# One array of weights per expert, two queues that fetch, and an earlier turning of tokens in a four-layer mixture network

**Profiler page.** One profiled execution on the slowest core, in us unless ns is written; L12 is line 12 of the kernel. 1 busy time (PEld: TensorE's weight loads), 2 busy tenths in 40 slices (PEclk: granted clock), 3 DMA queues, 4 the chain that ended last, 5 costly groups with the idle time before them and its releaser, 6 DMA issues. The chain is left out here.

```text
span 2387.6 us, 30014 instructions
## 1 busy us (share of the span) xinstructions
PE 1538.2 (64%) x10951; PEld 890.4 (37%) x10951; DVE 1097.0 (46%) x1630; ACT 801.5 (34%) x1391; POOL 723.3 (30%) x753
## 2 busy tenths in 40 slices
PE   6844486458772685278619825799999645387447
PEld 3522243224230243044204412477777422244224
DVE  6673443347760241066204303566666474353337
ACT  4421233124140343132214412366666422143113
POOL 3207300720117204510460072433332006400730
PEclk9977699679885798588759967899999868698769
DMA  5023523323011342110123310200000023432323
GB/s 148 1 92 105 172 98 103 90 90 131 19 48 34 106 108 62 38 31 17 51 78 89 100 39 22 60 1 2 1 2 2 2 74 108 161 122 84 108 82 124
DMA packets 101248, 167.47 MB, mean 70 GB/s; under 512 B 35656, under 2 KB 60424, under 8 KB 100456
## 3 DMA queue, kind: packets, MB, share of 16 engines
q1 hardware_dynamic: 80104, 125.61, 17.4%
q0 software_dynamic: 20992, 39.88, 5.3%
HBM read 139.46 MB, written 25.95 MB: 69 GB/s over the span
## 5 line engine op out<-in xcount | busy, mean ns | idle before, releaser
L1040 PE MATMUL ps<-tokens_high,w_high 64*128 64x512 f32 x768 | 187.6, 484 | 574.1 <-issue 235.4
L1040 PEld LDWEIGHTS ps<-tokens_high,w_high 64*128 64x128 f32 x768 | 79.6, 202 | 697.7 <-issue 283.1
L771 POOL DMA_INDIRECT sorted_board<-mx_by_laid,mx_by_rows x256 | 257.7, 1007 | 228.6 <-ACT mx_by_laid L681 151.8
L781 POOL DMA_INDIRECT mx_by_tokens<-out_board,mx_by_rows x256 | 250.3, 978 | 89.4 <-issue 76.8
L1416 ACT ACTIVATE mx_hidden<-ps,w_bias 128x1024 f32<-128x1024 f32 x128 | 133.8, 1118 | 372.4 <-remote 291.5
L1438 DVE SCALAR_TENSOR_TENSOR mx_gated<-ps,w_bias,mx_gates 128x512 f32<-128x512 f32 x64 | 48.1, 751 | 424.0 <-remote 273.9
L2456 DVE TENSOR_TENSOR c_near_weights<-c_near_hats 128x768 f32<-128x768 f32 x192 | 190.0, 1037 | 103.1 <-PE ps L2327 103.1
L1189 ACT ACTIVATE mx_hidden<-ps 128x1024 f32<-128x1024 f32 x128 | 130.9, 1026 | 305.7 <-remote 180.7
L1234 DVE TENSOR_TENSOR mx_hidden<-mx_hidden,mx_gates 128x1024 f32<-128x1024 f32 x128 | 156.3, 1222 | 154.4 <-ACT mx_hidden L1189 95.8
L1223 DVE TENSOR_TENSOR mx_hidden<-ps,mx_hidden 128x1024 f32<-128x1024 f32 (+1 forms) x128 | 123.1, 962 | 182.6 <-remote 158.7
L1040 PE MATMUL ps<-tokens_high,w_low 64*128 64x512 f32 x768 | 172.2, 428 | 26.6 <-issue 26.6
(11 more groups left out here) (278 smaller groups left out, 2444.0 us busy)
## 6 DMA issues: line engine op xcount, KB each, us to landing
mx_gates<-gate_board SPq DMA_DIRECT2D x128, 512.0 KB
mx_gates<-gate_board SPq DMA_DIRECT2D x128, 128.0 KB
mx_by_first<-in_f_first_of SPq DMA_DIRECT2D x96, 64.0 KB, 2.2
mx_by_tokens<-sorted_board POOLq DMA_DIRECT2D x8, 768.0 KB, 10.1
out_board<-mx_by_tokens POOLq DMA_DIRECT2D x8, 768.0 KB, 3.8
mx_by_second<-in_f_second_of SPq DMA_DIRECT2D x80, 65.0 KB, 2.0
mx_by_first<-in_f_first_of SPq DMA_DIRECT2D x80, 64.2 KB, 2.2
mx_by_tokens<-sorted_board POOLq DMA_DIRECT2D x8, 640.0 KB, 7.9
```

The costliest lines, as they stand in the source:

```text
L771: pool.indirect_dma_start(out=self.sorted_board, in_=self.laid[:, t // HALVES, half(t % HALVES)], in_offset=None, out_offset=bass.Indirect ...
L781: pool.indirect_dma_start(out=self.gathered[:, choice, t, :], out_offset=None, in_=self.out_board, in_offset=bass.IndirectOffsetOnAxis(ap= ...
L1040: last = pe.matmul(out[h], weights[w][half(h), w_own], tokens[t][half(h), t_own], start=(p == 0), stop=(p == 2))
```

**Old kernel.**

| | before |
|---|---|
| median of three runs | 2391.68 us (2378.3 to 2393.54) |
| the profiled execution's own time | 2389.38 us |
| its span | 2387.6 us |
| PE busy | 1538.2 us (64%) |
| DVE busy | 1097.0 us (46%) |
| ACT busy | 801.5 us (34%) |
| POOL busy | 723.3 us (30%) |
| sorted phase of layer 0, first start of the first layer's matmuls to last | 326.6 to 405.0 us |
| the same of layer 1 | 848.1 to 909.2 us |
| the same of layer 2 | 1300.8 to 1362.0 us |
| the same of layer 3 | 2122.6 to 2200.2 us |
| POOL idle before scatters until the turned tokens were kept, four layers | 151.8 us |

**Computes.**

```python
def _L0_ffn_ref(x, gate_w, gate_b, w1, w2, w3):          # layer 3 is alike
    ...
    top_probs, top_idx = jax.lax.top_k(probs, 2)
    top_probs = top_probs / jnp.sum(top_probs, axis=-1, keepdims=True)
    dispatch = jnp.sum(jax.nn.one_hot(top_idx, n_experts, dtype=x.dtype) * top_probs[..., None], axis=-2)
    h1 = jnp.einsum('bsd,edh->bseh', x, w1)
    h2 = jnp.einsum('bsd,edh->bseh', x, w2)
    hidden = jax.nn.silu(h1) * h2
    expert_out = jnp.einsum('bseh,eho->bseo', hidden, w3)
    return jnp.einsum('bseo,bse->bso', expert_out, dispatch)

def _L1_ffn_ref(x, Wg, bg, W1, b1, W2, b2):              # layer 2 is alike
    ...
    for e in range(E):
        h = jax.nn.gelu(xf @ W1[e] + b1[e], approximate=False)
        out = out + w_dense[:, e:e + 1] * (h @ W2[e] + b2[e])
    return out.reshape(B, L, D)
```

**Patch.**

- The weights of an expert are one DRAM array of 128 rows; the first layer's stand in it twice, once for each half of the partitions, so that either tile finds its own. A tile is one transfer instead of two.
- SyncE fetches the first tile of each turn and GpSimd the second. The ring has four turns instead of six.
- GpSimd fetches between its loads and its stores, and stores a quarter of the board when its turns are done, as before; the board is loaded in two parts instead of four.
- All of `lay` and its copies stand at the opening of the stage, behind the first steps' first layers and ahead of the first gates, instead of in steps 0 to 3.
- In GELU the second layer's bias is added by two VectorE instructions of 64 partitions, one for each tile.

```diff
-    RING, GROUPS = 6, 4
+    RING, LOADS, STORES = 4, 2, 4
...
-        self.first, self.second = sb("first", [P, self.RING, FW]), sb("second", [P, self.RING, 2, SW])
+        self.weights = sb("weights", [P, self.RING, 2, self.weights_of.shape[2]])
...
-    def fetch(self, sp, u):
+    def fetch(self, engine, u, a):
+        landed = self.s.weights[a][u % self.RING]
         if u == 0:
-            self.s.expert.wait(sp, 1)
+            self.s.expert.wait(engine, 1)
         if u >= self.RING:
-            self.s.out.wait(sp, u - self.RING + 1)
-        for a in range(2):
-            tile = a * self.TURNS + u
-            e = sp.value_load(self.expert[0:1, tile:tile + 1], min_val=0, max_val=self.E - 1)
-            landed = self.s.weights[u % self.RING].semaphore
-            sp.dma_start(self.first[half(a), u % self.RING, :],
-                         self.first_of[bass.ds(e, 1)].rearrange("e c n -> (e c) n")).then_inc(landed, 16)
-            sp.dma_start(self.second[:, u % self.RING, a, :],
-                         self.second_of[bass.ds(e, 1)].rearrange("e c n -> (e c) n")).then_inc(landed, 16)
+            self.s.out.wait(engine, u - self.RING + 1)
+        tile = a * self.TURNS + u
+        e = engine.value_load(self.expert[0:1, tile:tile + 1], min_val=0, max_val=self.E - 1)
+        engine.dma_start(self.weights[:, u % self.RING, a, :],
+                         self.weights_of[bass.ds(e, 1)].rearrange("e c n -> (e c) n")).then_inc(landed.semaphore, 16)
...
     def load(self, pool):
         self.s.scattered.wait(pool, 16 * 2 * self.NT)
-        for g in range(self.m.slots // self.GROUP):
-            pool.dma_start(self.own_group(g), self.group(self.sorted_board, g)).then_inc(self.s.loaded[g].semaphore, 16)
+        for g in range(self.LOADS):
+            pool.dma_start(self.own_group(g, self.LOADS), self.group(self.sorted_board, g, self.LOADS)).then_inc(
+                self.s.loaded[g].semaphore, 16)
+        for u in range(self.RING):
+            self.fetch(pool, u, 1)
 
     def store(self, pool):
-        for g in range(self.m.slots // self.GROUP):
-            self.s.turned.wait(pool, (g + 1) * (self.GROUP // 4))
-            pool.dma_start(self.group(self.out_board, g), self.own_group(g)).then_inc(self.s.stored.semaphore, 16)
+        turns = self.TURNS // self.STORES
+        g = 0
+        for u in range(self.RING, self.TURNS):
+            self.fetch(pool, u, 1)
+            if u - self.RING - 2 >= (g + 1) * turns:
+                self.store_group(pool, g)
+                g += 1
+        for g in range(g, self.STORES):
+            self.store_group(pool, g)
...
             if n == 0:
+                for unit in range(by.UNITS):
+                    small.free(pe, "lay", unit)
+                    by.lay(pe, unit, small.bank("lay", unit))
+                small.free(pe, "gates", 0)
                 gates.turn(pe, 0, small.bank("gates", 0))
...
-                  fetch_at=(14, 16, 18, 20, 22, 24), after=AFTER)
+                  fetch_at=(14, 16, 18, 20), after=AFTER)
```

More of the change, by code:

```diff
@@ L590, in serve @@
             if n in by_expert.fetch_at:
-                by_expert.fetch(sp, by_expert.fetch_at.index(n))
+                by_expert.fetch(sp, by_expert.fetch_at.index(n), 0)
             if n == by_expert.after + self.SLOTS - 1:
                 for u in range(by_expert.RING, by_expert.TURNS):
-                    by_expert.fetch(sp, u)
+                    by_expert.fetch(sp, u, 0)
         if last_layer:
@@ L640, in __init__ @@
         self.fetch_at, self.after = fetch_at, after
-        self.F, self.GROUP = m.hidden // P, m.slots // self.GROUPS
+        self.F = m.hidden // P
         NT, E = m.sorted_tiles, m.experts
@@ L644, in __init__ @@
         self.own = slice(HALVES * TILES - NT, HALVES * TILES)
-        self.first_of = k.ins[f"f{layer}_first_of"]
-        self.second_of = k.ins[f"f{layer}_second_of"]
-        FW, SW = self.first_of.shape[2], self.second_of.shape[2]
+        self.weights_of = k.ins[f"f{layer}_weights_of"]
         self.laid = sb("laid", [P, NT // HALVES, P])
@@ L656, in __init__ @@
         self.rows = sb("rows", [P, 2, NT], mybir.dt.int32)
-        self.passed, self.number = sb("passed", [1, m.tiles, E]), sb("number", [1, m.tiles])
+        passed = k.square[:].rearrange("p i c -> p (i c)")[0:1, 2 * E * NT:2 * E * NT + m.tiles * E]
+        self.passed, self.number = passed.rearrange("p (t e) -> p t e", e=E), sb("number", [1, m.tiles])
         self.expert = sb("expert", [1, m.tiles], mybir.dt.int32)
         self.tokens = sb("tokens", [P, m.slots, C])
-        self.first, self.second = sb("first", [P, self.RING, FW]), sb("second", [P, self.RING, 2, SW])
+        self.weights = sb("weights", [P, self.RING, 2, self.weights_of.shape[2]])
+        self.bias = 2 * P + self.F * C
         W = self.TILE
@@ L777, in gather @@
         if i == 0:
-            self.s.stored.wait(pool, 16 * (self.m.slots // self.GROUP))
+            self.s.stored.wait(pool, 16 * self.STORES)
         if unit >= 2 and i % 16 == 0:
@@ L808, in load, with group, own_group @@
+    def group(self, board, g, groups):
+        size = self.m.slots // groups * C
+        return board.rearrange("(p b) c -> p (b c)", p=P)[:, g * size:(g + 1) * size]
+    def own_group(self, g, groups):
+        size = self.m.slots // groups
+        return self.tokens[:, g * size:(g + 1) * size, :].rearrange("p b c -> p (b c)")
     def load(self, pool):
         self.s.scattered.wait(pool, 16 * 2 * self.NT)
-        for g in range(self.m.slots // self.GROUP):
-            pool.dma_start(self.own_group(g), self.group(self.sorted_board, g)).then_inc(self.s.loaded[g].semaphore, 16)
@@ new lines, in store, with store_group @@
+    def store(self, pool):
+        turns = self.TURNS // self.STORES
[7 more added lines that the diff above has]
+            self.store_group(pool, g)
+    def store_group(self, pool, g):
+        self.s.turned.wait(pool, (g + 1) * (self.TURNS // self.STORES))
+        pool.dma_start(self.group(self.out_board, g, self.STORES), self.own_group(g, self.STORES)).then_inc(
+            self.s.stored.semaphore, 16)
@@ L826, in columns @@
         def columns(u):
-            if 4 * u % self.GROUP == 0:
-                s.loaded[4 * u // self.GROUP].wait(pe, 16)
+            if u % (TURNS // self.LOADS) == 0:
+                s.loaded[u // (TURNS // self.LOADS)].wait(pe, 16)
             if u >= 2:
@@ L838, in first_layer @@
             s.columns.wait(pe, u + 1)
-            s.weights[u % self.RING].wait(pe, 16 * 4 * (u // self.RING + 1))
+            for a in range(2):
+                s.weights[a][u % self.RING].wait(pe, 16 * (u // self.RING + 1))
             if u >= 2:
@@ L844, in first_layer @@
                     last = pe.matmul(self.banks_of(u)[0][:, a, f * W:(f + 1) * W],
-                                     self.first[half(a), u % self.RING, f * P:(f + 1) * P],
+                                     self.weights[half(a), u % self.RING, a, f * P:(f + 1) * P],
                                      self.columns[half(a), u % 2, :], start=True, stop=True)
@@ L855, in second_layer @@
                 for a in range(2):
-                    last = pe.matmul(self.banks_of(u)[2][half(a), :], self.second[:, u % self.RING, a, f * C:(f + 1) * C],
+                    last = pe.matmul(self.banks_of(u)[2][half(a), :], self.weights[:, u % self.RING, a, 2 * P + f * C:2 * P + (f + 1) * C],
                                      self.hidden[:, u % 2, a, f, :], start=(f == 0), stop=(f == F - 1))
@@ L899, in activate @@
                     ins = act.activation(self.hidden[:, u % 2, a, f, :], source[:, a, f * W:(f + 1) * W], ACT.Gelu,
-                                         bias=self.second[:, u % self.RING, a, F * C + f:F * C + f + 1])
+                                         bias=self.weights[:, u % self.RING, a, self.bias + f:self.bias + f + 1])
             ins.then_inc(s.hidden.semaphore, 1)
@@ L932, in keep @@
                 s.turned_ps.wait(dve, u - 1)
-            dve.tensor_scalar(self.out[:, u % 2, :], self.banks_of(u)[2], self.first[:, u % self.RING, 2 * P:2 * P + 1],
-                              None, ALU.add).then_inc(s.out.semaphore, 1)
+            for a in range(2):
+                ins = dve.tensor_scalar(self.out[half(a), u % 2, :], self.banks_of(u)[2][half(a), :],
+                                        self.weights[half(a), u % self.RING, a, self.bias + 2:self.bias + 3], None, ALU.add)
+            ins.then_inc(s.out.semaphore, 1)
         def multiply(u):
@@ L992, in finish @@
                               (s.columns, TURNS), (s.first, TURNS), (s.hidden, TURNS), (s.out_ps, TURNS), (s.out, TURNS),
-                              (s.turned_ps, TURNS), (s.turned, TURNS), (s.stored, 16 * (m.slots // self.GROUP)),
+                              (s.turned_ps, TURNS), (s.turned, TURNS), (s.stored, 16 * self.STORES),
```

(52 more changed lines are left out.)

**Estimate beforehand.** The prediction took weight fetching, issued by SyncE alone, to bound the sorted phases, not TensorE. It summed 2392 - 72 (phases) - 8 (transposes) + 13 (ring of four) = 2325 us, range 2295 to 2365 us.

**After the run.** The kernel now needs 4.8% less time.

| | before | after |
|---|---|---|
| median of ten runs | 2386.95 us (2378.3 to 2393.54) | 2269.32 us (2256.58 to 2290.89) |
| ratio, 95% interval | | 0.9517 (0.9483 to 0.9551) |
| span of the profiled execution | 2387.6 us | 2267.1 us |

The change made the kernel 4.8% faster: 118 us by the medians, where the forecast of 2325 us lies 67 us under the 2392 us from which it was worked out and 62 us under the median of ten.

The account below looks back on a forecast made before the run.

Parts of the forecast that it names:

- One queue bounded the phase: Sorted phases: SyncE's four transfers a turn take 3.7 us; relieved, TensorE sets 2.3 us (SwiGLU) or 2.7 us (GELU).
- 72 us: Sorted phases: saving from relieved fetching, 25 us a SwiGLU layer and 11 us a GELU layer, two layers of each.
- 13 us for the smaller ring: Sorted phases: loss counted for four ring turns, leaving 4.4 us for issue and landing, which GpSimd's queue may miss.
- the way to a slower kernel: Sorted phases: GpSimd's fetches land after 8.7 us, 3.6 us a turn, about 2425 us; chance of slower by over 1% 0.06.
- the steps starve for gates while scatters run, wherever they lie: Dense steps beside the scatters: scatters starting 30 to 46 us sooner gain nothing.
- the moved transposes: Stage opening: 16 transposes a layer, 0.27 us each, move to where TensorE waits for VectorE's sorting; 8 us saved in all.
- 30 to 46 us: Scatters before the sorted phase: how much sooner they start after the change, counted as no gain.

**Why the prediction was right on the phase and wrong on the time.**

The kernel went from 2386.95 to 2269.32 us, 118 us less, for two causes of about equal weight. The first is the shorter sorted phases: with the changed fetching alone, and the turning of the tokens put back into the dense steps, it took 2324.75 us beside 2383.87 us before, 59 us less. The second is the turning at the opening, which lets the phases begin sooner: without it 2324.75 us, with it 2269.32 us. The forecast had the first cause nearly in full and gave the second 8 us.

- **One queue bounded the phase: right.** The prediction read from the old trace that SyncE, with four transfers a turn, set 3.7 to 4.0 us a turn, and that TensorE would set 2.3 us (SwiGLU) or 2.7 us (GELU) once SyncE was relieved. The phases fell from 280 to 213 us in sum, 67 us; the forecast was 72 us less 13 us for the smaller ring. That discount was too much: turns started 2.2 us apart with only a few waits for weights. Neither half of the relief was needed in full: merged transfers in SyncE's queue alone gave phases of 231 us, two queues with the old transfers 219 us.
- **A fetch in GpSimd's queue could land as late as 8.7 us (the way to a slower kernel): it did not.** It landed in 2.8 to 2.9 us. The Trainium skill, "DMA: Bandwidth & Descriptors" (Anatomy of one DMA, SWDGE path), gives 2.0 us plus the bytes over 436 GB/s, an estimate of 2.4 us for 160 KB; the trace has 0.4 us more.
- **The step that failed: "the steps starve for gates while scatters run, wherever they lie", so an earlier start of the scatters was counted as nothing and the moved transposes as their own 0.27 us each, 8 us in all.** Measured, the stretch from the row numbers (which the scatters need) to the phase fell by 58 us over four layers in the profiled executions, and taking the turning out of the opening again cost 55 us by the medians. Two things were missed, one in each kind of layer.
  - In GELU the transposes cost the dense steps more than their work. Put back into the steps they kept ScalarE waiting 9.8 us in one layer, and six steps took 24.0 us instead of 14.2 us. With the turning at the opening and GELU's scatters held back to their old start, 16 us after the row numbers, the two GELU stretches took 295 us in sum, against 294 us in the changed kernel and 312 us with the turning put back. So 17 of the 18 us are there without earlier scatters, and in GELU the earlier start itself was rightly counted as next to nothing. In SwiGLU the traces show no such cost of the transposes: with the scatters held back to 21 us after the row numbers the two stretches took 335 us, as with the turning put back.
  - In SwiGLU the standstill does not fill the whole time of the scatters. The steps ran on for 20 to 45 us under early scatters before they stalled. In the changed kernel the scatters began 23 us sooner after the row numbers than with the turning put back (the forecast said 30 to 46 us, from GpSimd's wait for the turned tokens, but the scatters need the row numbers too) and ended 17 and 22 us sooner, with 17 and 14 of the 32 steps done by then, against 17 and 18. The two stretches took 308 us instead of 335 us. Holding the scatters back cost 19 us by the medians.
- **The reading of the stall was wrong in kind too.** I took it for steps that lack gates. In the 68 us of layer 1's standstill before the change, VectorE's next gated step waited 69.7 us, until 786.9 us, while the transfer of its gates had landed at 713.1 us; what came last by the trace was the semaphore of TensorE's second layer (the row below has "remote", no releaser found). Of TensorE's own idle time there, much is put down to nothing that the profile shows (us in total, times, longest):

```profile
DVE mx_gated L1438 <- remote: 69.7, 1, 69.7
PE ps L1040 <- issue: 23.7, 8, 8.9
PE ps L1040 <- ACT mx_hidden L1416: 20.1, 2, 10.4
```

  The Trainium skill, "DMA: Bandwidth & Descriptors" (Queues, rings and completion order), says that each DMA engine takes turns between its queues; if so, I would expect small scatters only to thin out the gates. The trace shows the DMA engines 11% busy (33 GB/s) in this standstill, and TensorE, ScalarE, VectorE and SyncE nearly idle together. That points to a lack of instructions getting through, not of bandwidth.

What stays open: what holds the instructions back, and why the standstill sets in early in some SwiGLU layers and late in others. Under early scatters the two SwiGLU stretches were 150 and 157 us in the changed kernel, 153 and 151 us with SyncE fetching alone, but 154 and 169 us with only GELU's scatters held back, 167 and 168 us in the old kernel with the turning moved, and 174 and 168 us with two transfers for each tile in two queues. What tells them apart is how many of the 32 steps were done when the scatters ended: 14 to 17 in the layers of 150 to 157 us, 10 to 12 in those of 167 to 174 us; each step left took about 3.9 us. So earlier scatters alone do not shorten a SwiGLU stretch; they do where the steps run on beside them, and no run shows what decides that. The times of these kernels spread accordingly: 2257 to 2291 us for the changed one, against 2321 to 2326 us with the turning put back. Which part of the 118 us is SwiGLU's early scatters is therefore known to some 10 us only.

**What to carry to other kernels.**

Where one queue issues several small transfers with computed addresses for each turn, count its time per transfer against the compute of a turn; either fewer transfers or a second queue can make compute the bound again. A small operation amid busy steps can cost the waits of the engines that take part, and not only its own duration: move it to a place where those engines idle. When long work stalls everything else, ask what gets done before and beside it, and where it ends; that, and not the total of stalled time, sets what comes behind.

**What the runs showed of the hardware.**

Under a dense run of indirect transfers issued by GpSimd, the other engines got few instructions through. The standstill moved with the transfers: in layer 1 the longest gap between gated steps lasted from 10 to 68 us after the row numbers with scatters from 1 to 83 us, and from 25 to 96 us with scatters from 16 to 97 us. It did not set in with their first one, but up to 45 us later. The timeline of SyncE's queue in layer 3 of the kernel before, in the standstill (start us, duration us):

```profile
2040.78 0.70 SPq L797 DMA_DIRECT2D mx_by_first<-in_f_first_of  x1
2044.98 0.70 SPq L799 DMA_DIRECT2D mx_by_second<-in_f_second_of  x1
2053.44 1.39 SPq L797 DMA_DIRECT2D mx_by_first<-in_f_first_of  x1
```

Its two transfers of one tile stand 4.2 us apart, where outside the scatters they stood 0.66 us apart, and the trace's 34 instructions of SyncE between 2012 and 2054 us, register instructions among them, mostly start 0.70 or 1.40 us after one another. The scatters themselves keep a pace of 1.27 us. The figures of the DMA queues in the same stretch, 2010 to 2064 us:

```profile
DMA packets 2848, 3.94 MB, mean 73 GB/s; under 512 B 1391, under 2 KB 1647, under 8 KB 2847
...
q1 hardware_dynamic: 1488, 2.53, 14.2%
q0 software_dynamic: 1359, 1.39, 8.2%
```

The queue of the scatters (q0) keeps the 16 DMA engines 8.2% busy, SyncE's queue (q1) 14.2%. So it is not the DMA engines that were short in this stretch.
